# Routing cut into pieces between heads, zeroing moved from GpSimd to VectorE for the last heads, half a row added at the scaling, two banks for the experts' last product

## The chip, the cores and the metric

One core of one Trainium2 chip. The metric is the device time of one execution in microseconds (us); the median of several runs is compared.

## The reference

Two layers over 2048 tokens of width 128 (8 sequences of 256). Layer 0 is an attention with Taylor features and a small mixture. Layer 1, which the change touches, is this:

```python
# attention, 16 heads of width 8, rope on q and k
att = einsum('bhtd,bhsd->bhts', q, k) / sqrt(8);  att += causal_mask(-inf)
y = einsum('bhts,bhsd->bhtd', softmax(att), v);   x = layernorm(x + y @ W_o)
# mixture: 8 experts of hidden width 256, two for each token
top2 of x @ Wg.T;  p = softmax over the two scores
out = sum over the two: p * ((silu(x @ W1[e].T) * (x @ W2[e].T)) @ W3[e].T)
result = layernorm(x + out)
```

## The kernel before

Layer 0's parts (`attention0`, `feed_forward0`) come first and are the same in both kernels. Then `attention1` runs one loop of steps g, written out by hand for all engines. Every engine walks the same steps in order and waits on semaphores. In step g:

- TensorE (PE) makes the scores of head g + 23 (L1741, L1745, and L1749, which adds the mask), only to find their maxima, and the transposed scores of head g (L1743, L1747). There are 128 heads (`NH`), 16 for each of 8 batches b, so the maxima end with step 104.
- VectorE (DVE) reduces the maxima (L1560). There are two banks for them, so PE waits for the reduction of two heads ago.
- ScalarE (ACT) takes the exponential of head g into a ring of 8 (L1510).
- GpSimd (POOL) zeroes what lies above the diagonal of it (`affine_select`, L1456).
- Every four heads PE multiplies by V (L1770, three steps behind), ACT copies (L1516), PE turns the result (L1779), and DVE divides (L1582, L1587). Every 16 heads the output product of a batch follows (L1793), and its residual and norm: DVE (L1593, L520 to L527), POOL (L1469 to L1472), ACT (L1531).
- Between these lie the preparation of later batches (`prep_*`), and the routing of batches whose norm is done.

The routing runs by groups of batches (`GROUPS`), at steps that tables give. For a batch, TURN (PE transposes x, L950) and GATE (PE makes the 8 scores, L971; ACT copies them, L977). For a group, PICK (DVE: maximum, index, one-hot, counts; L985 to L1004), RANK (PE: places by prefix sums, L1016), PLACE and weigh (DVE, L1044 to L1070), and SEND: POOL scatters the rows of x, with weight and target, to a table in HBM by four indirect DMAs for each batch (L1084), one row list for each of the two experts and each tile of 128 tokens. `own(...)` lets DVE wait for its own last instruction before the next.

The mixture takes 39 tiles of 128 rows from that table. The first 16 (`TILES_A`) hold batches 0 to 5 and need their sends; the other 23 need all. `list_tiles` (DVE, L1099 to L1126, single-partition work) finds row and expert of each tile. From step 132 (`TILE`) on, tile k = g - 132 goes through the steps: load (SP, L1143), PE transpose (L1150), ACT high part (L1157), DVE low part (L1162), PE up (L1181 to L1183), ACT silu (L1190), DVE product (L1197), PE turn (L1205), ACT copy (L1213), PE down (L1224), DVE scaling by the weight (L1235), POOL indirect DMA to `parts` (L1243). Each of the steps 132 to 143 also carries what is left of the attention and the routing of batches 6 and 7.

`gather1` ends it: for four blocks of 512 tokens SP loads the two parts, POOL adds x (L1866), DVE adds both and makes the statistics (L1882, L520 to L527), POOL the factors (L1873 to L1876), ACT applies them (L1891), SP stores.

Of the kernel before, what the change touches and what calls it, by code (L numbers as in the profile page):

```python
# [20 lines left out]
F32 = mybir.dt.float32  # L21
# [38 lines left out]
GROUPS = ((0, 1, 2), (3, 4), (5,), (6,), (7,))  # L60
# [881 lines left out]

def group_tiles(n):
    return slice(2 * GROUPS[n][0], 2 * GROUPS[n][-1] + 2)

# [34 lines left out]
def route_top(dve, mem, n):  # L980
# [5 lines left out]
    own(dve, mem, i)  # L986
# [3 lines left out]
def route_pick(dve, mem, n):  # L990

    r, tt = mem["route"], group_tiles(n)
    T = tt.stop - tt.start
    idx, idf, oh, sel, cum, half = r["idx"], r["idf"], r["oh"], r["sel"], r["cum"], r["half"]
    for t in range(T):
        i = dve.max_index(idx[:, t, :], r["top"][:, tt.start + t, :], r["sc"][:, tt.start + t, :])
    own(dve, mem, i)
    own(dve, mem, dve.tensor_copy(idf[:, 0:T, :], idx[:, 0:T, 0:2]))
    own(dve, mem, dve.tensor_tensor(oh[:, 0:2 * T, :], mem["iota8"][:, None, :].to_broadcast([P, 2 * T, NE1]),
                                    idf[:, 0:T, :].rearrange("p t k -> p (t k)")[:, :, None].to_broadcast([P, 2 * T, NE1]), ALU.is_equal))  # L1000
    pairs = oh[:, 0:2 * T, :].rearrange("p (t k) e -> p t k e", k=2)
    own(dve, mem, dve.tensor_tensor(sel[:, tt, :], pairs[:, :, 0, :], pairs[:, :, 1, :], ALU.add))
    own(dve, mem, dve.tensor_reduce(half[:, :], oh[:, 0:2 * T, :].rearrange("p t e -> p e t"), AX.X, ALU.add))
    dve.tensor_tensor(cum[:, n + 1, :], cum[:, n, :], half[:, :], ALU.add).then_inc(mem["sel_ready"], 1)  # L1004
# [30 lines left out]
def route_place(dve, mem, n, bank):  # L1035

    r, tt = mem["route"], group_tiles(n)
    T = tt.stop - tt.start
    rb, prod, posf = r["rb"][:, 0:T, :], r["prod"], r["posf"][:, 0:2 * T]
    last = GROUPS[n][-1]  # L1040
# [3 lines left out]
    dve.tensor_tensor(rb, bank[:, 32:32 + T * NE1].rearrange("p (t e) -> p t e", e=NE1),  # L1044
                      r["first"][:, None, :].to_broadcast([P, T, NE1]), ALU.add).then_inc(mem["rk_read"], 1)
    dve.wait_ge(mem["rk_read"], n + 1)
    pairs, held = (a[:, 0:2 * T, :].rearrange("p (t k) e -> p t k e", k=2) for a in (r["oh"], prod))
    for k in range(2):
        i = dve.tensor_tensor(held[:, :, k, :], pairs[:, :, k, :], rb, ALU.mult)
    own(dve, mem, i)  # L1050
    own(dve, mem, dve.tensor_reduce(posf, prod[:, 0:2 * T, :], AX.X, ALU.add))
    dve.tensor_copy(r["pos"][:, tt, :].rearrange("p t k -> p (t k)"), posf).then_inc(mem["pos_ready"], 1)


def route_weigh(dve, mem, n):

    r, tt = mem["route"], group_tiles(n)
    first = GROUPS[n][0]
    dve.wait_ge(mem["ex_ready"], n + 1)
    own(dve, mem, dve.tensor_scalar(r["den"][:, tt], r["ex"][:, tt], 1.0, None, ALU.add))  # L1060
    own(dve, mem, dve.reciprocal(mem["XR"][:, tt, D], r["den"][:, tt]))
# [6 lines left out]
    slots = slice(2 * (first % 3), 2 * (first % 3) + tt.stop - tt.start)  # L1068
    dve.tensor_copy(mem["X2"][:, slots, D + 1].bitcast(U32), r["dest"][:, 1, tt])
    dve.tensor_tensor(mem["X2"][:, slots, D], mem["XR"][:, tt, D], r["ex"][:, tt], ALU.mult).then_inc(mem["prob_ready"], 1)  # L1070
# [137 lines left out]

def tile_copy(act, mem, k):
# [862 lines left out]
```

## Time and profile before

| | |
|---|---|
| median of 3 runs | 619.5 us (610.72, 619.5, 620.71) |
| the profiled execution | 618.04 us, of it 616.3 us from the first to the last instruction |
| PE / DVE / ACT / POOL busy | 522.0 / 374.6 / 276.2 / 305.8 us |
| mean granted TensorE clock | 0.876 of full |

Busy is time in which the engine has an instruction of the program in work. The granted clock is 1.00 or 0.50 at any moment (2.4 or 1.2 GHz); a fraction is a mean over a stretch. The layer 1 loop begins its first head at about 324 us, the tiles at 501 us, and the last norm at 590 us of the span.

### The profile page before, as it was taken

How to read it: one execution, taken by the hardware profiler on the slowest of the kernel's cores; microseconds unless marked ns; L12 is line 12 of the kernel's file. 1: busy time of each engine (PE TensorE's matmuls, PEld its weight loads, DVE VectorE, ACT ScalarE, POOL GpSimd, SP SyncE). 2: the span in 40 equal slices, each digit the busy share in tenths (PEclk: the TensorE clock that was granted, in tenths of full speed). 3: DMA queues.
4: the chain of work that ended last, by engine and by line, in shares of the span. 5: the costliest groups of instructions: out<-in, count | busy, mean ns of one | idle time of the engine just before them, and what ended most of it. 6: DMA issues, size and time to landing. Idle time of an engine off the chain costs nothing.

```text
span 616.3 us, 11785 instructions
## 1 busy us (share of the span) xinstructions
PE 522.0 (85%) x3944; PEld 386.5 (63%) x3944; DVE 374.6 (61%) x1054; ACT 276.2 (45%) x633; POOL 305.8 (50%) x427
## 2 busy tenths in 40 slices
PE   4899999999986799999869999998998848789910
PEld 3566677677665679899746666665655526568710
DVE  2468877877886443646554777777454516656624
ACT  3486665755741132221035665654454523345404
POOL 2165535635421541637543555556575726646545
PEclk9599999999989899999976999997575569689965
DMA  5962332131100588102032222212000012122252
GB/s 202 312 225 77 129 115 93 69 137 69 71 0 1 203 303 295 48 2 60 13 78 74 76 75 57 57 40 78 25 23 12 28 44 61 53 69 80 67 153 73
DMA packets 42578, 56.16 MB, mean 91 GB/s; under 512 B 6184, under 2 KB 27304, under 8 KB 42136
## 3 DMA queue, kind: packets, MB, share of 16 engines
q1 hardware_dynamic: 40248, 50.73, 25.3%
q0 software_dynamic: 2272, 4.69, 2.2%
q8 instruction: 33, 0.54, 0.4%
q14 instruction: 25, 0.20, 0.1%
HBM read 15.06 MB, written 14.52 MB: 48 GB/s over the span
## 4 chain that ended last, share of the span: by engine, by line
PE 50%; DVE 19%; POOL 11%; issue 10%; ACT 4%; DMA 4%; SPq 2%; POOLq 0%; ACTq 0%; DVEq 0%
PE f_O L812 7%; PE a_MI L496 5%; POOL f_parts L1243 5%; PE a_S L1741 4%; DVE a_UA L377 4%; PE a_Y L448 4%; PE a_YP L1770 3%; PE a_S L1749 3%; PE a_PJ L70 2%; PE a_S L434 2%; ACT a_UA L284 2%; DVE a_rr L368 2%; POOL f_rows L1084 2%; PE f_H L70 2%; DVE a_m L1560 2%
## 5 line engine op out<-in xcount | busy, mean ns | idle before, releaser
L237 POOL TENSOR_TENSOR a_Y<-a_Y 128x256 f32<-128x256 f32 x64 | 59.0, 925 | 97.2 <-ACT a_Y L276 97.1
L1560 DVE TENSOR_REDUCE a_m<-a_S 128x3 f32<-128x384 f32 x117 | 63.4, 554 | 42.7 <-PE a_S L1749 37.7
L377 DVE SCALAR_TENSOR_TENSOR a_UA<-a_UA,a_mask 128x768 f32<-128x768 f32 x64 | 68.4, 1077 | 28.1 <-ACT a_UA L284 27.6
L1456 POOL TENSOR_SCALAR_AFFINE_SELECT f_w<-f_w 128x256 f32<-128x256 f32 x128 | 51.9, 408 | 66.2 <-ACT f_w L1510 65.9
L284 ACT ACTIVATE a_UA<-a_S,a_one 128x768 f32<-128x768 f32 x64 | 57.7, 901 | 44.2 <-PE a_S L435 44.0
L1510 ACT ACTIVATE f_w<-a_ST 128x384 f32<-128x384 f32 x118 | 57.1, 491 | 44.2 <-PE a_ST L1747 40.4
L448 PE MATMUL a_Y<-a_UA,a_V 128*64 128x256 f32 (+1 forms) x512 | 58.4, 351 | 0.0
L1243 POOL DMA_INDIRECT f_parts<-f_w,a_aim x39 | 37.3, 957 | 27.2 <-DVE f_w L1235 20.4
L1743 PE MATMUL a_ST<-a_q,a_k 64*128 64x256 f32 x118 | 50.7, 441 | 0.0
L812 PEld LDWEIGHTS f_O<-w,f_hid 128*128 128x128 f32 x384 | 48.4, 191 | 3.2
L1741 PE MATMUL a_S<-a_k,a_q 64*128 64x256 f32 x105 | 44.5, 424 | 5.4 <-DVE a_m L1560 3.5
L812 PE MATMUL f_O<-w,f_hid 128*128 128x128 f32 x384 | 48.6, 275 | 0.0
L718 ACT ACTIVATE f_hid<-f_H,b 128x512 f32<-128x512 f32 x24 | 16.5, 687 | 56.9 <-PE f_H L72 56.9
L448 PEld LDWEIGHTS a_Y<-a_UA,a_V 128*64 128x64 f32 x512 | 32.1, 141 | 15.4 <-issue 1.5
L1741 PEld LDWEIGHTS a_S<-a_k,a_q 64*128 64x128 f32 x105 | 21.5, 205 | 25.2 <-issue 10.3
L1770 PE MATMUL a_YP<-f_w,a_V 128*32 128x128 f32 (+1 forms) x512 | 35.6, 408 | 0.0
L758 DVE TENSOR_SCALAR f_hid<-f_H,b 128x512 f32<-128x512 f32 x24 | 17.7, 747 | 28.5 <-PE f_H L72 28.5
L496 PE MATMUL a_MI<-a_wog,a_YN 128*128 128x128 f32 x256 | 32.1, 286 | 1.9 <-DVE a_YN L354 1.9
L496 PEld LDWEIGHTS a_MI<-a_wog,a_YN 128*128 128x128 f32 x256 | 30.8, 201 | 3.0 <-DVE a_YN L354 3.0
L1749 PE MATMUL a_S<-mask_b,ident_b 128*128 128x256 bf16 x105 | 32.4, 309 | 0.0
L1157 ACT ACTIVATE w_h<-a_ST 128x128 fp32r<-128x128 f32 x39 | 10.8, 278 | 47.4 <-PE a_ST L1150 37.2
L1224 PE MATMUL a_YP<-f_w,w 128*128 x156 | 27.6, 303 | 5.0 <-DVE f_w L1235 3.5
(323 smaller groups left out, 1389.2 us busy)
## 6 DMA issues: line engine op xcount, KB each, us to landing
f_rows<-f_w SPq DMA_DIRECT2D x1, 8580.0 KB, 25.9
a_q<-a_c_h SPq DMA_DIRECT2D x16, 256.0 KB, 2.5
a_q<-a_c_l SPq DMA_DIRECT2D x16, 256.0 KB, 2.6
a_k<-a_c_h SPq DMA_DIRECT2D x16, 256.0 KB, 2.5
a_k<-a_c_l SPq DMA_DIRECT2D x16, 256.0 KB, 2.6
a_V<-f_rows SPq DMA_DIRECT2D x39, 65.0 KB
f_w<-in_f_w SPq DMA_DIRECT2D x1, 2048.0 KB, 8.6
a_q<-a_c_h SPq DMA_DIRECT2D x16, 128.0 KB
```

The lines of the kernel that those rows point to most:

```text
L237: pool.tensor_tensor(Y2[:, v % 2, j, :], Y[:, v % 2, j, :], Y[:, v % 2, j, :], ALU.mult).then_inc(y2_ready, 1)
L284: act.activation(UA[:, j % 4, :, :], S[j % 2][:, :, 0:SW], ACT.Square, bias=one_col[:, 0:1], scale=0.25).then_inc(sq_done, 1)
L377: dve.scalar_tensor_tensor(UA[:, j % 4, :, :], UA[:, j % 4, :, :], 1.0, mask[:, None, :].to_broadcast([P, 2, SW]), ALU.add, ALU.mult).then ...
L448: i = pe.matmul(YP[j % 2][64 * par:64 * par + 64, t * P:L], V[:, v % 2, t, h * E0:(h + 1) * E0], UA[:, j % 4, par, cols], start=(t == 0), ...
L496: i = pe.matmul(MI[:, t * D:(t + 1) * D], YN[:, k, t * P:(t + 1) * P], w_og[:, k, :], start=(k == 0), stop=(k == NPAIR - 1))
L812: k = pe.matmul(O[i % 2][:, t * D:(t + 1) * D], hid[:, i % 2, c, t * P:(t + 1) * P], w2[:, c, :], start=(c == 0), stop=(c == NC - 1))
L1243: pool.indirect_dma_start(mem["parts"][:, :], bass.IndirectOffsetOnAxis(mem["aim"][:, slot:slot + 1], 0), mem["ys"][:, slot, :], None).the ...
L1456: pool.affine_select(out=v, in_=v, compare_op=ALU.is_ge, fill=0.0, base=0, pattern=[[0, 2], [1, P]], channel_multiplier=-1).then_inc(p_rea ...
L1510: act.activation(PT[:, g % 8, :], st_bank(g)[:, 0:SW], ACT.Exp, scale=D1 ** -0.5).then_inc(e_ready, 1)
L1560: dve.tensor_reduce(m3[:, b % 2, h % H1, :], s_bank(h)[:, 0:SW].rearrange("p (a n) -> p a n", a=3), AX.X, ALU.max).then_inc(max_done, 1)
L1741: pe.matmul(S[h % 2][:, 0:L], sq[:, P:L], sk[:, 0:L], start=True, stop=False, skip_group_check=True)
L1770: i = pe.matmul(YP[32 * i4:32 * i4 + 32, t * P:L], V1[:, b % 4, t, hg % H1, :], PT[:, hg % 8, cols], start=(t == 0), stop=(t == 1), skip_g ...
```

## The change

1. The routing groups become (0,1), (2,3), (4,), (5,), (6,), (7,) in place of (0,1,2), (3,4), (5,), (6,), (7,). PICK and PLACE are cut into ten functions, each with a table of steps of its own: for the first group TOP in step 60, INDEX 61, INDEX_REST 62, ONEHOT 63, CHOSEN 64, COUNT 65, RANK 67, BASE 68, HELD 69, PLACE 70, PROB 71, WEIGH 72. A piece waits for the piece before at its own beginning (`settle`), not at that one's end. TURN and GATE keep their steps (40 and 43, 56 and 59, and so on); the second group's RANK uses the bank of the transposes, `TR`.
2. The sends of batches 0 and 1 move to steps 74 to 88, those of 2, 3 and 4 to 105 to 117, one for each step; 5, 6 and 7 stay at 125 to 143.
3. From head 104 on (`DVE_ZERO`) DVE zeroes, one step later, by a minimum with a mask that is loaded in step 88; POOL zeroes heads 0 to 103.
4. ACT copies the gate scores ahead of the exponential of its step, not behind.
5. In the tiles ACT makes half of each row of x (`tile_half`), and DVE's scaling adds it, so that the two parts of a token hold x. The down product alternates between two banks.
6. `gather1` no longer adds x; SP loads one part and ACT the other; DVE adds blocks 0 and 2, POOL 1 and 3; DVE makes the bias.

```diff
-GROUPS = ((0, 1, 2), (3, 4), (5,), (6,), (7,))
+GROUPS = ((0, 1), (2, 3), (4,), (5,), (6,), (7,))
...
-        PICK = (77, 109, 120, 136, 142)
-        RANK = (79, 111, 122, 137, 142)
-        PLACE = (80, 112, 123, 138, 143)
-        SEND = ([range(82 + 8 * b, 90 + 8 * b, 2) for b in range(3)] + [range(114 + 8 * b, 122 + 8 * b, 2) for b in range(2)] +
-                [(125, 127, 128, 129), range(139, 143), (143, 143, 143, 143)])
+        TOP = (60, 92, 108, 120, 136, 142)
+        INDEX = (61, 93, 109, 121, 136, 142)
+        INDEX_REST = (62, 94)
+        ONEHOT = (63, 95, 109, 121, 136, 142)
+        CHOSEN = (64, 96, 109, 121, 136, 142)
+        COUNT = (65, 97, 109, 121, 136, 142)
+        RANK = (67, 99, 111, 122, 137, 142)
+        BASE = (68, 100, 112, 123, 138, 143)
+        HELD = (69, 101, 112, 123, 138, 143)
+        PLACE = (70, 102, 112, 123, 138, 143)
+        PROB = (71, 103, 113, 124, 138, 143)
+        WEIGH = (72, 104, 113, 124, 138, 143)
+        SEND = (range(74, 82, 2), range(82, 90, 2), range(105, 109), range(109, 113), range(114, 118),
+                (125, 127, 128, 129), range(139, 143), (143, 143, 143, 143))
...
+        DVE_ZERO = 104
...
-                if head_at(g) is not None:
+                if head_at(g) is not None and g < DVE_ZERO:
                     pool.wait_ge(e_ready, g + 1)
...
+                if head_at(g - 1) is not None and g - 1 >= DVE_ZERO:
+                    dve.wait_ge(e_ready, g)
...
+                    dve.tensor_tensor(v, v, keep[:, None, :].to_broadcast([P, 2, P]), ALU.min).then_inc(p_cut, 1)
...
+def tile_half(act, mem, k):
+    act.wait_ge(mem["txt_ready"], k + 1)
+    if k >= 2:
+        act.wait_ge(mem["tout_ready"], k - 1)
+    act.activation(mem["xs_half"][:, k % 2, :], mem["xs"][:, k % RING, 0:D], ACT.Copy, scale=0.5).then_inc(mem["half_ready"], 1)
...
 def tile_down(pe, mem, k, e):
     pe.wait_ge(mem["thc_ready"], k + 1)
-    if k >= 1:
-        pe.wait_ge(mem["tout_ready"], k)
+    if k >= 2:
+        pe.wait_ge(mem["tout_ready"], k - 1)
...
-    dve.tensor_scalar(mem["ys"][:, slot, :], mem["TO"][:, 0:D], mem["xs"][:, k % RING, D:D + 1], None, ALU.mult).then_inc(mem["tout_ready"], 1)
+    dve.wait_ge(mem["half_ready"], k + 1)
+    dve.scalar_tensor_tensor(mem["ys"][:, slot, :], mem["TO"][k % 2][:, 0:D], mem["xs"][:, k % RING, D:D + 1], mem["xs_half"][:, k % 2, :], ALU.mult, ALU.add).then_inc(mem["tout_ready"], 1)
...
+        def add(eng, i, done):
+            eng.wait_ge(mem["row_in"][i], 16 * len(range(i, TILES, 4)) + 32)
+            eng.tensor_tensor(first[:, tiles(i), :], first[:, tiles(i), :], second[:, tiles(i), :], ALU.add).then_inc(done, 1)
```

## Rows read from the trace of the kernel before

**Rows 1.** The page, the granted clock in tenths of full in 40 slices.

```profile
PEclk9599999999989899999976999997575569689965
```

**Rows 2.** Stretches of the exponentials (L1510): from:to, length, busy, count, granted clock.

```profile
380.00:399.00 19.00, 7.74 (x17) 1.00 0.24 63
399.00:419.00 20.00, 7.66 (x16) 1.00 0.23 59
419.00:446.00 27.00, 7.82 (x16) 0.56 0.16 46
...
455.60:489.60 34.00, 11.59 (x25) 0.50 0.06 18
```

**Rows 3.** Stretches, all engines: length, busy PE, PEld, DVE, ACT, POOL, granted clock.

```profile
334.00:415.00 81.00, 76.18 (x799) 52.67 (x792) 60.12 (x191) 48.68 (x132) 43.74 (x97) 1.00 0.22 57
...
415.70:422.50 6.80, 4.23 (x50) 2.76 (x47) 5.97 (x36) 2.82 (x7) 4.01 (x7) 1.00 0.33 84
...
449.80:453.20 3.40, 2.28 (x25) 1.58 (x21) 3.01 (x11) 1.46 (x4) 3.02 (x7) 1.00 0.15 43
...
472.00:476.00 4.00, 2.21 (x20) 1.24 (x12) 0.57 (x4) 1.88 (x5) 3.12 (x8) 0.50 0.05 17
```

**Rows 4.** Timeline of DVE, first and last row of the first PICK burst.

```profile
417.96 0.08 DVE L996 MATCH_VALUE_LOAD a_r_idx<-f_w,b 128x8 f32 x1
...
420.00 0.28 DVE L1004 TENSOR_TENSOR a_r_cum<-a_r_cum,a_r_half 128x8 bf16<-128x8 bf16 x1
```

**Rows 5.** Timeline of PE, the RANK that follows it.

```profile
420.38 0.18 PE L1016 MATMUL a_PJ<-a_r_sel,a_r_before_b 128*128 128x48 bf16 x1 [2.57 <-issue]
```

**Rows 6.** Groups by line, 334 to 415 us: count, busy, mean ns, idle before.

```profile
L1560 DVE TENSOR_REDUCE a_m<-a_S 128x3 f32<-128x384 f32 x70 | 37.8, 553 | 16.0 <-PE a_S L1749 15.7
...
L1456 POOL TENSOR_SCALAR_AFFINE_SELECT f_w<-f_w 128x256 f32<-128x256 f32 x70 | 28.4, 407 | 36.2 <-ACT f_w L1510 36.2
```

**Rows 7.** Line L1084, 420 to 500 us: ns min/median/max, first and last start.

```profile
L1084 POOL DMA_INDIRECT f_rows<-XR,a_r_pos x12: 958/974/1227, 425.6 to 494.5; - x12
```

**Rows 8.** The chain that ended last, 405 to 535 us: start, us, what.

```profile
472.40 1.04 POOL f_rows L1084
...
474.27 0.71 POOL a_rstd L1470
...
476.30 0.66 PE a_TR L950 x2
...
487.25 0.98 POOL f_rows L1084
...
495.80 2.28 DMA f_rows<-f_w,a_r_pos
...
499.55 1.79 DMA a_V<-f_rows
```

**Rows 9.** Groups by line, 545.4 to 589.7 us, columns as in rows 6.

```profile
L1224 PE MATMUL a_YP<-f_w,w 128*128 x108 | 17.9, 288 | 2.4 <-DVE f_w L1235 1.6 <-issue 0.7
...
L1197 DVE TENSOR_TENSOR w<-a_S,w 128x256 f32<-128x256 f32 x25 | 10.6, 425 | 1.1 <-ACT w L1190 1.1
...
L1157 ACT ACTIVATE w_h<-a_ST 128x128 fp32r<-128x128 f32 x23 | 6.4, 278 | 19.9 <-PE a_ST L1150 19.9
```

**Rows 10.** Timeline, ACT's copy of the last four heads.

```profile
494.77 0.38 ACT L1516 ACTIVATE w<-a_YP 128x256 f32<-128x256 f32 x1 [2.65 <-PE a_YP L1770]
```

**Rows 11.** Stretch of the later tiles, columns as in rows 3.

```profile
545.40:589.70 44.30, 41.30 (x258) 33.40 (x256) 27.06 (x103) 20.77 (x74) 25.72 (x27) 1.00 0.25 71
```

**Rows 12.** The chain that ended last, 590 us to the end.

```profile
596.56 1.18 POOL f_w L1866
...
602.11 1.15 DVE f_var L527
...
603.27 0.70 DVE f_w L1882
```

**Rows 13.** Timeline, PE behind the norm of batch 4 (step 98 on DVE).

```profile
452.12 0.38 PE L1741 MATMUL a_S<-a_k,a_q 64*128 64x256 f32 x1 [1.12 <-DVE a_m L1560]
```

More of the change, by code:

```diff
@@ L985, in route_top, with route_index @@
         i = dve.max(r["top"][:, t, :], r["sc"][:, t, :])
-    own(dve, mem, i)
+    mark(mem, i)
+    settle(dve, mem)
     dve.tensor_tensor(r["dlt"][:, tt], r["top"][:, tt, 1], r["top"][:, tt, 0], ALU.subtract).then_inc(mem["dlt_ready"], 1)
-def route_pick(dve, mem, n):
+def route_index(dve, mem, n, part):
+    r, first = mem["route"], group_tiles(n).start
+    for t in range(2 * part, 2 * part + 2):
+        i = dve.max_index(r["idx"][:, t, :], r["top"][:, first + t, :], r["sc"][:, first + t, :])
+    mark(mem, i)
@@ L992, in route_pick, with route_onehot @@
+def route_onehot(dve, mem, n):
     r, tt = mem["route"], group_tiles(n)
     T = tt.stop - tt.start
[L994 to L1004, printed above, removed]
+    settle(dve, mem)
+    mark(mem, dve.tensor_copy(r["idf"][:, 0:T, :], r["idx"][:, 0:T, 0:2]))
+    settle(dve, mem)
@@ L1540, in _ @@
                     tile_copy(act, mem, tile_at(g, 3))
+                    tile_half(act, mem, tile_at(g, 3))
         @block.vector
@@ L1880, in _ @@
+            dve.memset(neg_half[:, :], -0.5).then_inc(norm_step, 1)
             for i in range(NBLK):
-                dve.wait_ge(pair_ready, i + 1)
-                dve.tensor_tensor(first[:, tiles(i), :], first[:, tiles(i), :], second[:, tiles(i), :], ALU.add).then_inc(acc_ready, 1)
-                dve.wait_ge(acc_ready, i + 1)
-                norm_stats(dve, first[:, tiles(i), :], stats[:, i], mv[:, i], var[:, i, :], TB, mem["ln_step"], 2 * (NBLK + NB + i), var_ready)
+                if i in ON_POOL:
+                    dve.wait_ge(pool_added, ON_POOL.index(i) + 1)
+                else:
+                    add(dve, i, norm_step)
+                    dve.wait_ge(norm_step, stepped(i))
+                for t in range(TB):
+                    k = dve.bn_stats(stats[:, i, t, :], first[:, TB * i + t, :])
+                k.then_inc(norm_step, 1)
+                dve.wait_ge(norm_step, stepped(i) + 1)
+                for t in range(TB):
+                    k = dve.bn_aggr(mv[:, i, t, :], stats[:, i, t, :])
+                k.then_inc(norm_step, 1)
+                dve.wait_ge(norm_step, stepped(i) + 2)
+                dve.tensor_scalar(var[:, i, :], mv[:, i, :, 1], LN_EPS, None, ALU.add).then_inc(norm_step, 1)
+                if i >= 1:
+                    bias(i - 1)
@@ L2045, in layouts @@
     a["iota8"] = f(np.broadcast_to(np.arange(NE1, dtype=np.float32), (P, NE1)))
+    a["keep"] = np.where(m <= n, np.float32(3e38), np.float32(0.0))
     a["before_b"] = f((m < n).astype(bf16))
```

187 lines of the change are left out of this document (123 added, 64 removed).

## The prediction

> **What bounds the kernel now.** I read the page first, for the granted clock in slices: it is full through most of the span, falls in the 28th slice and stays near one half for most of six [rows 1]. So I next asked for stretches of 16 heads. Sixteen heads take 19.0 us at the full clock; the next sixteen take 20.0, the next 27.0 at a mean clock of 0.56, and the 24 heads from 104 on take 34.0 us at half clock, 1.4 us each [rows 2].
>
> What stood ahead of the fall is in the stretches. From 415.7 to 422.5 us PE is busy 4.23 of 6.8 us while DVE is busy 5.97, and behind it the clock is at one half. The clock is back by 449.8, and falls again behind the stretch to 453.2, in which PE is busy 2.28 of 3.4 us and DVE 3.01; before all this, from 334 to 415 us, PE is busy 76.18 of 81 us and the clock holds [rows 3]. In the first of the two DVE works off the whole PICK of three batches, 417.96 to 420.28 us [rows 4], and RANK on PE starts at 420.38 after 2.57 us idle [rows 5]. The reader is to see one queue: a burst of tiny instructions on DVE stands ahead of what PE waits for, PE idles, and then PE pays for it at half clock for 24 us. Both times the clock fell, PE had idled behind DVE's queue.
>
> After the heads the bound changes to POOL, then to PE and DVE by turns in the tiles, then to a chain over DVE and POOL; these come with their parts.
>
> **The change part by part.** The sum is made against the profiled execution, 618.04 us, 1.74 above its span and 1.5 below the median of the three runs. The lowest of them, 610.72, lies 9 us under the median. That is the size of the first term, so some executions of the kernel before may escape the fall already.
>
> *Routing in pieces.* The burst ahead of RANK goes: COUNT is in step 65, RANK in 67, and the largest piece between is 0.3 to 0.7 us. If the clock then holds from step 79 to 96, the two stretches of 20.0 and 27.0 us become two of 19.0 [rows 2]: 47 - 38 = **-9 us**. It bounds at 0 (it falls anyway) and -9 for this stretch. What it costs: the pieces of the first group are four tiles instead of six, some 4 us of DVE over 13 steps. DVE sits idle 16.0 us before 70 reductions [rows 6], 0.23 us for each step, 3 us in 13 steps. So it lies nearly beside; if not, PE waits 1 us. The second group (steps 92 to 104) costs the same again. The sends of two batches in steps 74 to 88 now run at the full clock: 8 at 0.974 us and some 0.2 us of issue [rows 7] are 9.4 us on POOL, which has 0.407 us of zeroing for each head [rows 6] and is busy 43.74 of 81 us without sends [rows 3]; 0.54 x 19 + 9.4 = 19.6 us in steps that take 19. The ring of eight heads gives it three steps of slack. Gate scores ahead of the exponential free the bank earlier, 0 to 0.4 us in each of the gates. Together I take **+0.5 us**, from -1 to +3.
>
> *Zeroing on DVE, sends in a row.* In step 117 PE turns batch 5, whose norm waited on POOL behind a send (472.40) and a zeroing; its factor starts at 474.27, the turn at 476.30 [rows 8], and PE is busy only 2.21 of the 4 us from 472 [rows 3]. POOL has no zeroing there after the change and one send in each step of 1.4 us: it is ready when the statistics are. By the idle time of PE in that stretch, **-2.5 us**, between 0 and -3.5. The new minimum of 128 x 256 on DVE is not in the trace. The nearest row is the product of the same size, 0.425 us [rows 9]; below it nothing excludes 0.3. DVE has lost a reduction of 0.553 us for each head from step 105 on [rows 6], so 24 x 0.43 = 10 us lies in time that was used before or idle. It stands behind the exponential and ahead of routing pieces in DVE's queue: MAX and WEIGH of batch 5 come up to 0.5 us later. The list of tiles, eighteen small instructions in a row at 0.2 to 0.3 us each (estimated from the small one in [rows 4]), 4 us in step 124, now stands ahead of the zeroing of heads 124 to 127, and so of the last product with V.
>
> *The gate to tile 0.* Six sends and the zeroing between them run on POOL from 487.25 to the last, issued at 495.80 and landed 2.28 us later; the first tile arrives for 501.48 (the load of 499.55 takes 1.79) [rows 8]. With batch 4 sent by step 117 and no zeroing, four sends follow each other from about that same 487.25: with 0.974 us [rows 7] and 0.3 of issue they take 5.1 us, and the last is issued at 491.1 instead of 495.80. That is 4.7 us earlier. What is late next is ACT's copy of the last heads, done at 495.15 [rows 10], which may come 0.8 us later behind the list; tile 0 needs it, and load and send still end behind it. **-4.5 us**, between -2 and -6.
>
> *Tiles.* From 545.4 to 589.7 PE is busy 41.3 of 44.3 us at the full clock [rows 11] in which 27 tiles get their down product: 1.64 us for each. Of the idle time 1.6 us of 2.4 is the down product waiting for DVE's scaling of the tile before [rows 9]; this is what the second bank removes, and no more, since the rest is PE at work. The half row costs ACT a copy of 128 x 128, 0.278 us by the high part's row, where ACT waits 19.9 us before 23 of these [rows 9], 0.87 us each: hidden. DVE's scaling gets a third operand of 128 x 128, half the product's size, so it stays under 0.425 us [rows 9], and DVE is busy 27.1 of 44.3 us [rows 11]. For the 39 tiles **-2 us**, between -5 and +2.
>
> *The end.* POOL's addition of 1.18 us ahead of the first one on DVE goes: -1.2. The small DVE instruction of a block takes 1.15 us [rows 12] where such ones take 0.2, while POOL adds; two of these lie on the chain: -1.9. DVE makes two additions of 0.70 us [rows 12] less: -1.4. It makes four biases of 0.2 us, of which two to four lie on the path: +0.5. Loads from two queues start earlier by some tenths, which I don't count. **-4 us**, between -2 and -5.
>
> The Trainium skill, "Perfetto Trace Analysis", section "Optimizing Scalar/DVE Operations", says that POOL and DVE share a port pair that a two-port instruction of DVE holds alone, so that moving work from one to the other may not help. By that rule the end would keep one such wait of 0.9 us for each addition left on POOL, and give -2.5 in place of -4. The same section says that splitting instructions lets others finish sooner if the engine isn't saturated, and that grouping is better if it is.
>
> Sum: -9 + 0.5 - 2.5 - 4.5 - 2 - 4 = -21.5, with the 0.5 us by which MAX and WEIGH come later left in the bounds; 618 - 21.5 = 596.5, **596 us**.
>
> **The rivals.**
>
> *The clock falls once more, earlier.* The norm of a batch is itself a burst on DVE; behind batch 4's PE idled 1.12 us [rows 13], in the very stretch ahead of the second fall [rows 3]. With COUNT just ahead of it in step 65 and BASE and HELD behind, or with POOL full in steps 74 to 88, PE may idle as long there. Against it: no single piece is as long as the norm, and from 334 to 415 us three such norms passed. Then the first term is given back and 24 us at half clock come earlier: 596 + 9 + 1 = 606 us.
>
> *The clock holds to the end of the heads.* Without maxima the 24 last heads need PE 0.8 us each at the full clock by halving what it does at half clock plus waits, ACT 0.7 to 0.8. 24 x 0.95 = 23 us instead of 34 [rows 2] would give 11 us more, less 2 for POOL, whose 12 sends in a row then are the slower: 587 us. For it: POOL is free of zeroing. Against it: the fall at step 101 came from a norm that is still there.
>
> *The change doesn't do what it says.* RANK waits as long on COUNT because DVE lags PE anyway, and batch 5's norm waits on its statistics, not on POOL. Then only the gate, tiles and end give something, half of it: 612 us.
>
> *Slower: the half row ties ACT to DVE.* `tile_half` makes ACT wait for DVE's scaling two tiles back, ahead of the next high part. That scaling waits for PE's down product, and the next transpose waits for the low part behind that high part. From the point where the half row ends later than 0.87 us after the copy, each tile gets longer; at +0.9 us for each of 39 tiles it is +35 us on 596: 631 us. Against it: by the order of the steps DVE is done with that tile about 0.8 us before ACT asks.
>
> **How the numbers follow.** The forecast, 596 us, gets 0.50; the earlier fall, 606, 0.22; the clock held, 587, 0.12; nothing from pieces, 612, 0.10; slower, 631, 0.06. The point is that of the likeliest. The range leaves out the slower case and part of the last but one: 586 to 611 us, which takes in the bounds of the parts. By 2% of 619.5, about what a measurement of this kernel tells from no change, faster is below 607.1: the forecast, the clock held, and slightly more than half of the earlier fall, 0.74; within 2% the rest of it and the case of 612, 0.20; slower 0.06.
>
> **What would show it.** In the profile after: RANK of the first group without an idle time above 1 us; a granted clock of 1.00 through all heads to about 98; sixteen heads in 19 to 20 us throughout; the turn of batch 5 without two idle us of PE ahead of it; sends of batch 5 back to back and tile 0 about 4 us nearer to the last heads; 1.6 us for each late tile, no wait of PE's down product for DVE; from the last send, at 590 us before, to the end 22 us instead of 26. The prediction is wrong if a stretch before head 96 shows one half, if DVE idles less than PE in steps 60 to 72, or if ACT shows waits for DVE in the tiles.

## The result, and the profile after

The changed kernel takes 600.35 us (median of 10 runs, 598.18 to 604.22) against 612.83 us for the kernel before on the same chip (median of 10, 607.66 to 620.71): a ratio of 0.982, with a 95% interval of 0.978 to 0.986. A second comparison on another chip gave 601.57 against 614.14 us, 0.980 (0.977 to 0.984). So the change is worth 1.8 to 2.0%, some 12 us. The time lies in the range of the prediction and 4 us above its point; 2% of 612.83 us would be 12.3 us, so the gain can't be told from that limit. Here and below the ratios leave out runs more than 1.5% above the fastest of their kernel, the medians do not.

The profiled execution took 601.55 us (span 599.8). Against 618.04 us that is 16.5 us less, where the sum of the prediction was 21.5. I profiled either kernel twice. The stages between the same events, in us, with the forecast for each (heads are told by the start of their exponential, tiles by their first transpose):

| stage | before | before again | after | after again | forecast |
|---|---|---|---|---|---|
| start to head 64 | 399.9 | 400.5 | 401.7 | 399.0 | 0 |
| head 64 to 104 | 56.9 | 56.9 | 44.8 | 44.9 | -8.5 |
| head 104 to 127 | 32.8 | 32.8 | 32.8 | 31.6 | -2.5 |
| head 127 to tile 0 | 11.9 | 12.0 | 6.9 | 8.3 | -4.5 |
| tile 0 to the last row sent | 88.6 | 90.7 | 90.5 | 92.3 | -2 |
| last row sent to the end | 26.3 | 26.4 | 23.1 | 23.4 | -4 |

Heads 64 to 104 gave more than was forecast, the stage to tile 0 about as much, the end three quarters; heads 104 to 127 gave nothing in one pair and half in the other, and the tiles lost 1.6 to 1.9 us. A part of each number is the execution's own: up to head 64 the two profiles of the changed kernel differ by 2.7 us. Now the views, in the order of the rows of before. The page of after, its granted clock in 40 slices; the dip behind the 27th slice of before [rows 1] has gone, and one remains, three slices later:

```profile
PEclk9779999999999899999995799999998559789975
```

Stretches of the exponentials after, columns as in [rows 2]:

```profile
401.00:420.00 19.00, 7.55 (x17) 1.00 0.23 62
420.00:437.50 17.50, 7.56 (x16) 1.00 0.29 79
437.50:446.00 8.50, 3.87 (x9) 1.00 0.01 2
446.00:479.50 33.50, 11.38 (x25) 0.72 0.09 29
```

Sixteen heads that took 27.0 us take 17.5, and full clock lasts through both stretches at which it fell before (heads 80 to 94 and 95 to 103). But the last 25 exponentials, at a mean clock of 0.72 instead of 0.50, take 33.5 us instead of 34.0: a higher clock, and no time for it. The RANK that follows the first pieces (PE's timeline) has no idle time ahead of it any more, where [rows 5] has 2.57 us:

```profile
404.72 0.19 PE L1047 MATMUL a_PJ<-a_r_sel,a_r_before_b 128*128 128x32 bf16 x1
```

All engines in stretches, columns as in [rows 3]; first the quiet stretch, then heads 98 to 109, heads 110 to 116, and the turn of batch 5 (heads 117 to 125):

```profile
338.00:419.00 81.00, 77.31 (x812) 53.07 (x810) 63.84 (x227) 48.62 (x131) 47.05 (x102) 1.00 0.23 61
...
440.00:453.00 13.00, 11.93 (x130) 7.64 (x128) 11.64 (x59) 7.87 (x21) 7.18 (x13) 1.00 0.05 17
453.00:464.80 11.80, 3.86 (x39) 2.69 (x39) 5.88 (x28) 3.79 (x11) 9.19 (x12) 0.83 0.15 45
464.80:476.50 11.70, 10.69 (x66) 6.88 (x66) 7.30 (x39) 6.31 (x17) 1.40 (x2) 0.50 0.04 13
```

The third row matters: PE is busy 3.86 of 11.8 us, no compute engine is busy more than half of it, only POOL is (9.19), and behind it the clock is at one half. ACT's timeline has two waits in it that no program order explains:

```profile
460.34 0.49 ACT L1594 ACTIVATE f_w<-a_S 128x384 f32<-128x384 f32 x1 [4.01 <-remote]
464.02 0.49 ACT L1594 ACTIVATE f_w<-a_S 128x384 f32<-128x384 f32 x1 [3.19 <-remote]
```

The scores that these exponentials read stand in PE's rows as ended at 456.8 and 457.9 us. Yet the exponentials start at 460.34 and 464.02: PE's completions arrive late, and several at one moment. I call this a stop of PE. The ends in PE's rows are modelled, so whether the work was late or only its report can't be told from them. The chain of waits names nobody for it:

```profile
456.32 3.99 another core or an unknown queue
460.36 3.68 another core or an unknown queue
```

Where it falls POOL sends rows one behind the other, batches 2 to 4, twelve of them from 448.6 to 464.5 us; then come the four of batch 5. All sixteen of the stretch from 440 to 500 us, from the view of their line, answer to [rows 7], and the chain of waits behind them to [rows 8]:

```profile
L1135 POOL DMA_INDIRECT f_rows<-XR,a_r_pos x8: 955/958/1068, 448.6 to 479.5; - x8
L1135 POOL DMA_INDIRECT f_rows<-f_w,a_r_pos x8: 954/958/1064, 449.9 to 480.7; - x8
```

```profile
476.86 1.03 POOL f_rows L1135
478.20 0.96 POOL f_rows L1135
479.46 0.95 POOL f_rows L1135
480.72 2.45 DMA f_rows<-f_w,a_r_pos
...
484.29 1.76 DMA a_V<-f_rows
```

Batch 5's sends now follow each other at 1.3 us, as forecast; before, six took from 487.25 to 495.80. In the later tiles (a stretch of all engines, then groups by line as in [rows 9] and [rows 11]):

```profile
529.80:573.00 43.20, 38.15 (x244) 31.06 (x243) 25.46 (x96) 25.29 (x97) 23.27 (x25) 1.00 0.25 72
```

```profile
L1284 PE MATMUL a_YP<-f_w,w 128*128 x52 | 8.2, 280 | 0.0
...
L1264 ACT ACTIVATE rope<-a_V 128x128 f32<-128x128 f32 x25 | 7.8, 314 | 0.0
...
L1208 ACT ACTIVATE w_h<-a_ST 128x128 fp32r<-128x128 f32 x23 | 6.4, 276 | 15.7 <-PE a_ST L1201 10.0 <-PE a_S L1234 3.3 <-remote 2.3
...
L1296 DVE SCALAR_TENSOR_TENSOR f_w<-a_MI,a_V,rope 128x128 f32<-128x128 f32 x12 | 4.1, 344 | 0.0
```

25 tiles in 43.2 us are 1.73 us each, where [rows 11] has 1.64. No down product waits for DVE any more, the half row's copy takes 0.314 us (0.278 was forecast) and the scaling 0.344 us, and still nothing is gained: part of ACT's wait for PE is "remote" now, and PE is idle 5.05 us of the stretch, 3.0 before. That part is one stop (ACT's timeline):

```profile
545.19 0.28 ACT L1208 ACTIVATE w_h<-a_ST 128x128 fp32r<-128x128 f32 x1 [2.30 <-remote]
```

At the end the chain is another (first the chain of waits, then the timeline), where [rows 12] has sums and norms:

```profile
580.69 8.00 DMA f_w<-f_parts
...
588.75 1.27 POOL f_w L1963
```

```profile
583.49 0.69 DVE L1963 TENSOR_TENSOR f_w<-f_w 128x512 f32<-128x512 f32 x1 [7.88 <-DMA f_w<-f_parts]
...
585.54 1.10 DVE L2003 TENSOR_SCALAR f_var<-f_mv 128x4 f32<-128x4 f32 x1
```

Of the sums only the last, POOL's of 1.27 us, is on the chain; the loads of the rows are on it, for 8.00 us.

### The profile page after: what moved, and what is told of

Read it like the earlier page. It is cut to its first block, busy times and chain, and to the rows that moved or that the text cites. A ratio compares the mean times of both kernels' runs of the same rounds, so it can differ in the third digit from the quotient of the medians.

```text
span 599.8 us, 11880 instructions
## 1 busy us (share of the span) xinstructions
PE 502.5 (84%) x3945; PEld 374.8 (62%) x3945; DVE 379.2 (63%) x1100; ACT 283.0 (47%) x672; POOL 291.3 (49%) x393
## 4 chain that ended last, share of the span: by engine, by line
PE 46%; DVE 19%; issue 9%; POOL 9%; DMA 6%; ACT 5%; SPq 3%; another core or an unknown queue 1%; ACTq 0%; POOLq 0%; DVEq 0%
PE f_O L812 7%; PE a_MI L496 5%; POOL f_parts L1304 5%; DVE a_UA L377 4%; PE a_Y L448 4%; PE a_S L1843 4%; PE a_S L1851 2%; PE a_PJ L70 2%; PE a_S L434 2%; DVE a_rr L368 2%; DMA a_k<-a_c_l 2%; PE a_YP L1875 2%; ACT a_UA L284 2%; PE f_H L70 2%; PE f_H L71 1%
## 5 line engine op out<-in xcount | busy, mean ns | idle before, releaser
L377 DVE SCALAR_TENSOR_TENSOR a_UA<-a_UA,a_mask 128x768 f32<-128x768 f32 x64 | 67.8, 1067 | 28.2 <-ACT a_UA L284 27.9
L1538 POOL TENSOR_SCALAR_AFFINE_SELECT f_w<-f_w 128x256 f32<-128x256 f32 x104 | 41.8, 408 | 47.2 <-ACT f_w L1594 47.0
L1843 PE MATMUL a_S<-a_k,a_q 64*128 64x256 f32 x105 | 41.7, 397 | 7.2 <-DVE a_m L1643 3.7
L1845 PE MATMUL a_ST<-a_q,a_k 64*128 64x256 f32 x118 | 46.4, 403 | 0.1
L718 ACT ACTIVATE f_hid<-f_H,b 128x512 f32<-128x512 f32 x24 | 16.5, 688 | 56.7 <-PE f_H L72 56.7
L1843 PEld LDWEIGHTS a_S<-a_k,a_q 64*128 64x128 f32 x105 | 20.1, 192 | 25.1 <-DVE a_m L1643 11.7
L434 PE MATMUL a_S<-a_q,a_k 64*128 64x256 f32 x128 | 25.7, 395 | 6.0 <-DMA a_k<-a_c_l 6.0
L1851 PE MATMUL a_S<-mask_b,ident_b 128*128 128x256 bf16 x105 | 30.7, 292 | 0.0
L1875 PE MATMUL a_YP<-f_w,a_V 128*32 128x128 f32 (+1 forms) x512 | 30.7, 362 | 0.0
L1213 DVE TENSOR_TENSOR w_h<-a_ST,w_h 128x128 fp32r<-128x128 f32 x39 | 11.3, 290 | 27.8 <-ACT w_h L1208 15.2
## 6 DMA issues: line engine op xcount, KB each, us to landing
f_rows<-f_w SPq DMA_DIRECT2D x1, 8580.0 KB, 25.9
```

The lines of the kernel that those rows point to most:

```text
L377: dve.scalar_tensor_tensor(UA[:, j % 4, :, :], UA[:, j % 4, :, :], 1.0, mask[:, None, :].to_broadcast([P, 2, SW]), ALU.add, ALU.mult).then ...
L1843: pe.matmul(S[h % 2][:, 0:L], sq[:, P:L], sk[:, 0:L], start=True, stop=False, skip_group_check=True)
L1845: pe.matmul(st_bank(g)[:, 0:L], kk[:, 0:P], qq[:, 0:L], start=True, stop=True)
L1851: pe.matmul(S[h % 2][:, P:SW], mem["ident_b"][:, :], mem["mask_b"][:, :], start=False, stop=True, skip_group_check=True).then_inc(s_ready, 1)
```

## The experiments

Each is the changed kernel with one edit, unless told otherwise. Ratios are to the kernel before on the same chip, with a 95% interval. The edits of times of steps are in the tables of the block of heads.

**Routing as before** (`routing_old`):

```diff
-GROUPS = ((0, 1), (2, 3), (4,), (5,), (6,), (7,))
+GROUPS = ((0, 1, 2), (3, 4), (5,), (6,), (7,))
-TOP = (60, 92, 108, ...)   INDEX ... COUNT = 61 to 65, ...   RANK = (67, 99, 111, ...)
+TOP = (77, 109, 120, ...)  INDEX = ONEHOT = CHOSEN = COUNT = (78, 110, 121, ...)  RANK = (79, 111, 122, ...)
-SEND = ..., range(105, 109), range(109, 113), range(114, 118), ...
+SEND = ..., range(98, 106, 2), range(114, 122, 2), range(122, 130, 2), ...
```

> The changed kernel with the routing of before: five groups, PICK and PLACE as bursts of VectorE in one step, RANK two steps after the turn to it, sends of batches 0 to 4 two steps apart. Zeroing by VectorE, half rows, two banks and the new end stay. Theory A (the pieces hold the clock, and that is worth its heads): the granted clock falls to one half near the burst of group 0 at head 78 to 82, heads 80 to 96 take 26 to 27 us again instead of 17.6, and the time is 604 to 609 us, against 600.4 of the changed kernel. Theory B (the pieces hold the clock, but twelve sends in a row and a clock that falls at head 115 give it back): the fall is there, but heads 112 to 120 take 11 to 12 us instead of 15, and the time is 599 to 603 us. Theory C (the fall at head 80 has nothing to do with the burst): heads 80 to 96 stay under 20 us.

Measured: 607.02 us, ratio 0.989 (0.981 to 0.996). The six times fall into two clumps: 602.88, 602.91, 602.97, and 611.07, 611.35, 615.65. The mean granted clock that every run left splits the same way: 0.910 to 0.912 in the lower clump, 0.881 to 0.892 in the upper one. The profiled execution is of the lower clump. RANK waits for its burst as before:

```profile
419.62 0.18 PE L1047 MATMUL a_PJ<-a_r_sel,a_r_before_b 128*128 128x48 bf16 x1 [2.58 <-issue]
```

The clock falls 1.5 us behind it, but only from 421.1 to 424.5 us, not for 24 us, and heads 64 to 104 take 48.7 us (44.8 after, 56.9 before); heads 80 to 96 take 19.6. Heads 104 to 127 take 28.2 us instead of 32.8. So A and B both hold in part: the clock falls behind the burst, for a length that differs between executions, and the last heads do better with the sends of before. By its number, under 20 us for heads 80 to 96, C came true in this execution; its reason did not, since the clock fell right behind RANK's wait. The run changes groups, bursts and sends together, so it can't share the 6 us out among them.

**The kernel before once more.**

> The kernel before once more, for a second profile of it. Its median lies 5 us under its profiled execution. Theory A (the fall of the clock at head 80 is a matter of luck from one execution to the next): a run of 608 to 613 us shows the fall at head 80 shorter or not at all, and heads 80 to 96 in under 24 us; one of 618 us shows it as known. Theory B (the fall is always there and the 5 us lie elsewhere): heads 80 to 96 take 26 to 27 us in a run of 608 to 613 us too.

Measured: 620.99 us, and the same picture within 0.1 us (PE's timeline, then the stretches of the exponentials; columns as in [rows 5] and [rows 2]):

```profile
421.02 0.18 PE L1016 MATMUL a_PJ<-a_r_sel,a_r_before_b 128*128 128x48 bf16 x1 [2.57 <-issue]
```

```profile
399.60:419.60 20.00, 7.68 (x16) 1.00 0.22 57
419.60:446.60 27.00, 7.80 (x16) 0.57 0.17 47
```

Both profiled executions of the kernel before lie 5 to 7 us above its median (618.04 and 620.99 against 612.83 and 614.14), both of the changed kernel within 1.2 us of theirs. The long fall costs 8 to 9 us where it comes (56.9 us for heads 64 to 104 against 48.7 in `routing_old`, where it was short), and the 27 unprofiled runs of the kernel before in these two comparisons spread from 607.7 to 620.7. Their clocks say what happened: the 17 of the second comparison had a mean granted clock of 0.884 to 0.904, with the fastest run (609.49 us) at 0.904 and the slowest (617.92) at 0.884, against 0.876 and 0.877 in the profiled executions. From the median, 0.893, I estimate some 20 us less at half clock than in the profiled execution (0.016 of 616 us, twice). So most runs of the kernel before escape the larger part of the falls that the profiles show; which of the falls, only a profile of such a run would tell.

**The changed kernel once more**, as the yardstick:

> The changed kernel once more, unchanged, as the yardstick of this call. If the idle stretches of the exponentials of heads 114 to 116 and the slower tiles (16 to 38 in 38.5 us) belong to the kernel, they are in this profile too, and the time is 598 to 603 us; if they were the doing of one execution, heads 112 to 120 take 9 to 11 us here and the tiles 37 us.

Measured: 601.57 us, ratio 0.980 (0.977 to 0.984). The two long waits of ACT at heads 114 and 115 are not there, but heads 104 to 112 take 11.7 us, 8.9 in the first profile, so the stop came earlier and shorter; the clock falls at 454.8 instead of 460.7 us. Heads 104 to 127 take 31.6 us and the later tiles 39.4 (tile 16 to 38). The stop belongs to the kernel, its place and parts to the execution.

**A burst ahead of the same RANK** (`burst`), everything else as changed, the sends too:

```diff
-TOP = (60, 92, ...)  INDEX = (61, 93, ...)  ONEHOT = (63, 95, ...)  CHOSEN = (64, 96, ...)  COUNT = (65, 97, ...)
+TOP = (65, 97, ...)  INDEX = ONEHOT = CHOSEN = COUNT = (66, 98, ...)
 RANK = (67, 99, ...)  BASE = (68, 100, ...)
-HELD = (69, 101, ...)  PLACE = (70, 102, ...)  PROB = (71, 103, ...)  WEIGH = (72, 104, ...)
+HELD = PLACE = (68, 100, ...)  PROB = WEIGH = (69, 101, ...)
```

> The changed kernel with the first two groups of routing as bursts of VectorE again, ahead of the same RANK (TOP at steps 65 and 97, INDEX to COUNT all at 66 and 98, RANK at 67 and 99, BASE, HELD and PLACE at 68 and 100, PROB and WEIGH at 69 and 101); groups, sends, zeroing, tiles and end as changed. Theory A (TensorE waits at RANK for the burst, and this idle time makes the clock fall in some executions and not in others): the times fall into two clumps, one at 598 to 602 us and one 6 to 12 us above, as three of six did with the routing of before; where the clock falls, it is near head 67 or 99. Theory B (four tiles' burst is too short for it; only six tiles' was long enough): one clump at 599 to 603 us. Theory C (the two clumps come from the order of the sends): one clump as well.

Measured: 610.03 us (12 runs, 606.18 to 616.11), ratio 0.994 (0.992 to 0.997), 8.5 us above the changed kernel of the same comparison. RANK waits longest of all (PE's timeline), and the clock falls behind it (stretches of the exponentials):

```profile
404.44 0.18 PE L1047 MATMUL a_PJ<-a_r_sel,a_r_before_b 128*128 128x32 bf16 x1 [2.73 <-issue]
```

```profile
399.00:421.00 22.00, 7.44 (x16) 0.92 0.21 56
421.00:439.00 18.00, 7.66 (x17) 1.00 0.24 65
439.00:450.50 11.50, 3.81 (x8) 0.85 0.01 1
```

In DVE's timeline a batch's norm (401.73 to 402.7) and the burst (402.61 to 404.34) stand in a row ahead of it. The second group's RANK waits as long, and the clock falls 1.0 us behind it (PE's timeline):

```profile
444.97 0.18 PE L1047 MATMUL a_TR<-a_r_sel,a_r_before_b 128*128 128x32 bf16 x1 [2.77 <-DVE a_r_cum L1035]
```

Heads 64 to 104 take 51.8 us, 6.9 more than as pieces, with two short falls of 3.4 us each. Most of this is the idle time itself: in heads 64 to 80 and 96 to 104 PE is idle 4.1 us more than in the changed kernel, and busy 2.8 us longer at the lower clock. The clock's part was probably larger in the other runs, which had 0.875 to 0.903 where the profiled one, at 607.71 us, had 0.907. This is the largest effect of the study and comes from the layout of the steps alone: the same instructions, the same RANK. A holds in its mechanism, at both groups; the times are one wide clump rather than two.

**Zeroing on POOL again** (`zero_pool`):

```diff
-DVE_ZERO = 104
+DVE_ZERO = 128
```

> The changed kernel with the zeroing of heads 104 to 127 back on GpSimd; all else as changed. Theory A (the forecast's: zeroing on GpSimd costs the turn of batch 5 some 2.5 us and puts the sends of batch 5 apart, so tile 0 comes 3 to 5 us later against the last heads): 604 to 609 us. Theory B (it only adds the twelve sends in a row to the way of the zeroing, and this costs more than either): heads 104 to 120 take over 28 us instead of 23.6, and the time is over 609 us. Theory C (zeroing was hidden): 600 to 602 us.

Measured: 603.97 us, ratio 0.984 (0.979 to 0.989), just under A's 604 and above C's 602. Tile 0 comes 0.8 to 2.2 us later behind the last head, where A had 3 to 5. Heads 104 to 127 take 32.8 us, no less than before, and head 127 to tile 0 9.1 instead of 6.9 and 8.3. By the ratios the zeroing on VectorE is worth some 2 us, which is within their error; by the profile it lies behind the last head, and none at the turn of batch 5.

**The sends spread in pairs** (`sends_spread`) **and two steps apart** (`sends_two`):

```diff
-SEND = ..., range(105, 109), range(109, 113), range(114, 118), ...
+SEND = ..., (105, 106, 108, 109), (111, 112, 114, 115), (117, 118, 120, 121), ...   # sends_spread
+SEND = ..., range(105, 113, 2), range(113, 121, 2), range(121, 125), ...            # sends_two
```

> The changed kernel with the sends of batches 2 to 4 spread over steps 105 to 121 in pairs with an empty step between them, instead of twelve in a row at steps 105 to 117. Theory A (the two idle stretches of the exponentials of heads 114 to 116, 4.0 and 3.2 us, come from the twelve sends in a row): the stretches go, heads 112 to 120 take 9 to 11 us instead of 15, full clock lasts until head 120 or later, and the time falls by 4 to 7 us to 593 to 596 us. Theory B (they come from something else near step 114): they stay where they were, and the time is 599 to 602 us. Theory C (the sends only move into the turn of batch 5 and delay its routing): heads 112 to 120 get faster, but the last head to tile 0 grows by as much.

> The changed kernel with the sends of batches 2 and 3 two steps apart (steps 105 to 119) and those of batch 4 at steps 121 to 124; all else as changed. Theory A (rows sent in a row hold TensorE's completions up, rows two steps apart do not): heads 104 to 127 take 28 to 29.5 us, as with the order of before (28.3), against 31.7 to 32.8 with twelve in a row, and the ratio to before is 0.971 to 0.977. Theory B (only the place of the stop changes, since eight sends in a row now stand at the turn of batch 5): heads 104 to 127 take 31 us or more, and the ratio is 0.979 to 0.983.

Measured: 600.02 us, ratio 0.977 (0.973 to 0.982), and 599.28 us, ratio 0.982 (0.977 to 0.986). In the profiles tile 0 comes 36.4 and 36.6 us behind head 104, against 39.7 and 39.9 of the changed kernel, and the spans are 596.6 and 595.2 us, the shortest of all. A stop is there in both, once at head 114 and once at head 127 (ACT's timelines, one fence each):

```profile
457.07 0.87 ACT L1594 ACTIVATE f_w<-a_S 128x384 f32<-128x384 f32 x2 [3.14 <-remote]
```

```profile
475.46 0.49 ACT L1594 ACTIVATE f_w<-a_S 128x384 f32<-128x384 f32 x1 [4.01 <-remote]
```

So a gain of 3 us to tile 0 is shown by one profile each, but the medians show 1 us or none. Of the first, A holds in its direction alone: heads 112 to 120 take 11.7 us (15.6 and 11.6 in the changed kernel's two profiles, 9 to 11 forecast), one of the two waits is still there, the clock falls at head 116 and not behind 120, and the time is B's. Of the second B holds.

**Sends out of the way** (`sends_late`): batch 2 at steps 105 to 108, batches 3 and 4 behind batch 5.

```diff
-SEND = ..., range(105, 109), range(109, 113), range(114, 118), (125, 127, 128, 129), ...
+SEND = ..., range(105, 109), (130, 130, 130, 130), (131, 131, 131, 131), (125, 127, 128, 129), ...
```

> The changed kernel with the sends of batches 3 and 4 moved behind those of batch 5, to steps 130 and 131; batch 2's stay at 105 to 108, so no row is sent between steps 109 and 124. Tile 0 must come some 8 x 1.27 = 10 us later against the last head, which is not the question. Theory A (sends in flight hold TensorE's completions up): no exponential of heads 109 to 124 waits over 2 us beyond its scores, heads 112 to 120 take 9 to 11 us, and the clock stays at full up to head 120. Theory B (the stop belongs to the stretch, some 118 us behind the rise of the clock, whatever the queues do): an idle stretch of 3 to 7 us between heads 110 and 117 is there again. The time is 606 to 612 us either way.

Measured, one profile: 607.97 us. Between steps 109 and 124 there is no stop, heads 104 to 127 take 28.4 us, and the full clock lasts to 457.3 us, head 116, where batch 5's turn waits 2.30 us for its norm. POOL has neither a send nor a zeroing there; it has been idle for 5.01 us when the statistics come (PE's and POOL's timelines):

```profile
458.12 0.66 PE L961 MATMUL a_TR<-ident,XR 128*128 128x128 f32 x2 [2.30 <-ACT XR L1613]
```

```profile
455.64 0.28 POOL L1551 TENSOR_SCALAR a_r_n_mean<-a_mv 128x2 f32<-128x2 f32 x1 [5.01 <-DVE a_var L527]
```

A stop is there again behind the last head, where the twelve sends now stand in a row (ACT's timeline):

```profile
477.67 0.38 ACT L1600 ACTIVATE w<-a_YP 128x256 f32<-128x256 f32 x1 [3.74 <-remote]
```

The stop moved with the sends: A, in one execution, but for its clock, which fell at head 116 and not behind 120. Over all profiles of changed kernels, heads 104 to 127 take 28.2 and 28.4 us with the order of before or the sends away, 28.9 and 29.4 in pairs, and 31.6 to 32.8 in seven of seven with twelve in a row; with `sends_two` it is 32.2, of which the stop at head 127 is 4.0. The place of the clock's fall goes the same way: head 116, at batch 5's turn, in all five without twelve in a row (`sends_two` among them), and for the first time at heads 108 to 114 in all seven with them. The fall at batch 5's turn is not the sends' doing.

**Tiles and end of before** (`tiles_end_old`), **one bank** (`one_bank`), **no half row** (`two_banks_no_half`):

```diff
-mem["TH"], mem["XT"], mem["HT"], mem["TO"] = S, ST[0], ST[1], (YP, MI)      # one_bank, tiles_end_old
+mem["TH"], mem["XT"], mem["HT"], mem["TO"] = S, ST[0], ST[1], (YP, YP)
-    if k >= 2: pe.wait_ge(mem["tout_ready"], k - 1)
+    if k >= 1: pe.wait_ge(mem["tout_ready"], k)
-    dve.scalar_tensor_tensor(mem["ys"]..., mem["xs_half"][:, k % 2, :], ALU.mult, ALU.add)    # no half row, tiles_end_old
+    dve.tensor_scalar(mem["ys"]..., ALU.mult)
-                    tile_half(act, mem, tile_at(g, 3))
+    (and gather1 of the kernel before, three sums, all loads on SP's queue)
```

> The changed kernel with the tiles and the end of before: no half row, one bank for the down products, three sums at the end with those of GpSimd, all row loads on one queue. The heads' part is the changed one. By the traces the end gained 3.2 us (from the last send) and the tiles lost 1.2 us, so the time should rise by 2 to 602.4 us. Theory A (the half row and the second bank cost the tiles what the trace shows): tiles 16 to 38 take 36.6 us again instead of 38.5, the end 26.5 us instead of 23. Theory B (the slower tiles come from the earlier start and the chip's doings in that execution, not from the edit): tiles 16 to 38 stay at 38 to 39 us, and the time is 603.5 to 605 us.

> The changed kernel with one bank for the down products again (each tile's products wait until VectorE has scaled the tile before); half rows, end and heads as changed. Theory A (the second bank is worth what the forecast gave it): VectorE's later start of the scaling, with the half row to be added, now stands on TensorE's way, tiles 16 to 38 take 41 to 43 us instead of 38.5 to 39.4, and the ratio to before rises from 0.980 to 0.984 to 0.987. Theory B (the tiles go by something else, as the tiles of before took 39.3 us beside the changed heads): they stay at 38 to 40 us, ratio 0.979 to 0.983.

> The changed kernel without the half rows: VectorE's scaling is one product again, ScalarE has one operation less per tile, and the end is that of before with three sums, one of them with the token's row; two banks stay. Theory A (the half row's operation on ScalarE is hidden, and only the end counts): tiles 16 to 38 stay at 38 to 40 us, from the last row sent to the end 26 us instead of 23.2, ratio 0.984 to 0.988. Theory B (the operation ties ScalarE to VectorE and costs the tiles 2 to 3 us): tiles 16 to 38 in 36 to 37 us, the end the same 26, and the ratio 0.979 to 0.983.

Measured: 603.34 us, ratio 0.982 (0.978 to 0.987); 599.42 us, 0.981 (0.976 to 0.985); 599.67 us, 0.981 (0.976 to 0.985). All three are the changed kernel's ratio. The profiles, from tile 0 to the last row sent and from there to the end: 90.8 and 25.9 us; 93.4 and 23.2; 88.6 and 25.8. With the tile code of before but the changed heads, the later tiles take 39.3 us (tile 16 to 38), not 36.6 or 38.1 as in the two profiles of before, and the down product waits more for DVE, 3.6 us of 44.2 against 1.6 of 44.3 in [rows 9]:

```profile
L1282 PE MATMUL a_YP<-f_w,w 128*128 x101 | 17.2, 291 | 3.7 <-DVE f_w L1293 3.6
```

B of the first is the nearer one: the slower tiles are not the price of the half row and the bank alone. Of `one_bank` B holds (38.4 us, ratio 0.981). Of `two_banks_no_half` the tiles, 39.0 us, and the end are A's and the ratio is B's.

The stops tell the banks apart. From tile 16 to 38 ACT has one to three waits of over 2 us on "remote" (2.1 to 2.6) in each of the ten profiles with two banks, and none in the four with one (both of before, `tiles_end_old`, `one_bank`). There the down product waits for DVE instead, 1.6 to 3.6 us in all. So the second bank takes one wait away and the stops come in its place: 36.6 to 39.3 us with one bank, 38.5 to 41.0 with two. Why stops go with the second bank no row shows.

By the medians the second bank is worth nothing that 0.5% would show, and the half row gives the end 2.4 to 2.8 us and, by this one profile, takes 2 to 4 us from the tiles (the next kernel, without it too, takes 92.0 there, so this stays open).

**Put together** (`combined`): no half row, two banks, sends in pairs, the end of before with its loads on two queues.

```diff
-        SEND = ..., range(105, 109), range(109, 113), range(114, 118), ...
+        SEND = ..., (105, 106, 108, 109), (111, 112, 114, 115), (117, 118, 120, 121), ...
...
-                    tile_half(act, mem, tile_at(g, 3))
     (scaling and sums as before; fetch, on SP for one part and on ACT for the other, stays)
```

> A version put together from the runs: the changed kernel without half rows (scaling and sums as before, two banks kept), the sends of batches 2 to 4 in pairs as in the run with spread sends, and the end of before with its row loads on two queues as in the changed one. Theory A (the half rows take from the tiles what they give to the end, and twelve sends in a row cost the heads 3 us in every execution): tile 0 comes 36 to 37.5 us behind head 104, the tiles to the last row take 87 to 89 us, the end 25 to 26, and the ratio to before is 0.970 to 0.976. Theory B (what such a version gains in one stage is taken by a stop of TensorE in another, as the medians of the runs so far say): the ratio is 0.977 to 0.982, like that of the changed kernel.

Measured: 598.93 us (596.76 to 602.80), ratio 0.979 (0.974 to 0.984), the lowest median of all and not to be told from the changed kernel. B. The end takes 26.7 us with the same sums as four kernels whose loads go by one queue: 25.8 and 25.9 above, 26.3 and 26.4 in the two profiles of before. The load of the first rows is the reason: the first sum starts 4.8 us behind the first issue, 3.7 in the kernel without half rows. Over all profiles it is 3.7 to 4.4 us with one queue (four) and 4.4 to 4.8 with two (ten). (The chain of waits, of this kernel and then of the one without half rows; it counts from the first issue in the one, from the second, 0.43 us later, in the other.)

```profile
576.76 4.60 DMA f_w<-f_parts
581.37 0.02 issue
581.41 0.10 issue
581.50 1.18 POOL f_w L1971
```

```profile
576.02 3.15 DMA f_w<-f_parts
```

## Why the prediction was right, and where it was wrong

*The anchor.* The sum of -21.5 us was made against one profiled execution of 618.04 us. I wrote that "some executions of the kernel before may escape the fall already", and then counted the fall in full. By the medians the kernel before stands 5 us lower; against those the forecast of 596 was a gain of 17, and 12 were measured. That the point came within 4 us is luck in part: the heads gave more than their term and the tiles and last heads less. Profile to profile, 16.5 and 19.7 us were measured.

*Routing in pieces, -9 + 0.5.* Right in mechanism and low in size: heads 64 to 104 lost 12 us in both pairs of profiles. In the first pair heads 64 to 80 gave 2.1, where RANK's wait had stood, 80 to 96 gave 8.4 (sixteen heads take 17.6 us, and I had counted 19.0), and 96 to 104 gave 1.6, since the second fall, at head 101, did not come either, which I had kept as a rival. `burst` shows that the idle time at RANK is the cause, both by itself and by the clock that falls behind it: it costs 6.9 us in those heads and 8.5 in the median. The pieces cost nothing: 19.2 us for heads 64 to 80. The rival of the earlier fall did not come; that of the clock held to the end came for half of the last heads, and its "less 2 for POOL, whose 12 sends in a row then are the slower" named the right engine and about half of the price.

*Zeroing on VectorE, sends in a row, -2.5.* This step failed, twice. I priced the twelve sends by POOL's own time alone. Heads 104 to 127 took 32.8 and 31.6 us, not 30.3, in spite of a higher clock. `zero_pool` shows that the zeroing gave nothing there, and the profiles with other orders that the twelve in a row cost some 3 to 4 us; the medians show 1 us at most. How a send holds up PE's completions no row shows. And taking POOL off the way of batch 5's norm did not take away PE's wait. In `sends_late` POOL is free when the statistics come, and the turn follows them by 2.6 us, 4.2 before; but PE is there earlier and waits 2.30 us at the turn, 1.65 before. What is left is the norm's own way over DVE, POOL and ACT. That the norm "waits on its statistics, not on POOL" stood among my rivals. The row that I took the term from also has less than I wrote: 4.00 - 2.21 = 1.8 us of idle time, not 2.5.

*The gate to tile 0, -4.5.* Right: -5.0 and -3.7, by the four sends in a row; by `zero_pool` 0.8 to 2.2 of it hang on the zeroing.

*The tiles, -2.* This step failed: +1.9 and +1.6, which is still inside its bounds of -5 to +2. What I counted is there (no wait of the down product for DVE, the half row in ACT's idle time, at 0.314 us instead of 0.278), but the idle time came back as late completions of PE. In the later tiles every profile with two banks has them and none with one, so there they go with the second bank; the tiles of before beside the changed heads have none and are slow too, by the down product's wait. The slower case, ACT tied to DVE, is not seen: `tile_half` stands with 0.0 us of idle time ahead of it.

*The end, -4.* Right in what goes and short by 0.9. All sums but one came off the chain, and the loads, of which I wrote that they "start earlier by some tenths, which I don't count", are what is late next: the rows of the last block land 9.6 us behind the first issue (579.1 to 588.7), and the first sum starts 4.4 us behind it, 4.1 before, though each queue has half as many loads. `combined` has the two queues without the other edits of the end, and they cost 0.3 to 0.9 us, by one profile. The Trainium skill, "DMA: Bandwidth & Descriptors", section "Issuing engines are not separate DMA queues", says that transfers started by several engines run on the same 16 DMA engines and interleave, and that a second issuer only saves the time of issuing. The runs agree: the second queue did not bring the first sum forward, 4.4 to 4.8 us behind the first issue against 3.7 to 4.4. Of the rule on the shared port, quoted ahead, the trace shows half: of two sums left on POOL, one (585.36 to 586.62) has a small instruction of VectorE beside it that takes 1.10 us, the other none. So the end gave -3.1, between the two figures.

## What to carry to other kernels

Lay what a PE instruction waits for out in pieces, steps ahead of it: the same instructions as a burst in the step before cost 8.5 us of 602, since PE's two idle times of 2.7 us took the full clock with them. Profile the kernel before twice and look at the spread of its times before a stretch of half clock is priced, and at the granted clock of each run; what falls in one execution may not in the median. And where a change frees a queue (POOL's here), don't fill it at once: price transfers in a row by what stands beside them too, and loads of one block on two queues by when the later one lands. A wait that an edit takes away is a gain only if the next profile shows no new one: the second bank ended the wait for DVE, and the stops took its place.

## What the runs showed that I had not expected

PE's completions can stand still for 2 to 4 us while its own rows show the work as ended, and then arrive together. In the heads, or right behind the last, it was seen in the profiles of the changed kernels alone, most with twelve sends in a row; in the first tiles every profile has it, the kernel before too, where an ACT copy waits 3.16 us on "remote"; in the later tiles it comes with the second bank alone. A hardware rule for it, or whether the profiling takes part, was not found.

A fall of the clock behind the same idle time of 2.6 us lasted 3.4 us in `routing_old` and 24 us in the kernel before (421.1 to 424.5 and 422.5 to 446.4 us), with the same burst ahead of it.
